# Rounding the quantised tiles on VectorE instead of GpSimd, with two buffers for the tile that the down product reads

### What is the reference?

```python
def fp4_quant_dequant(x):          # blocks of 16 along the last dim, E2M1 grid
    scale = max(max|xb| / 6, 1e-12)
    return _GRID[searchsorted(_MID, |xb / scale|)] * sign(xb) * scale
def fp4_linear(x, w): return fp4_quant_dequant(x) @ fp4_quant_dequant(w).T
...
# x: 4 batches x 512 rows x 128 channels; 16 heads of 8; hidden width 352; all f32
sa, ca, ga, sb, cb, gb = (silu(c) @ wmod).reshape(4, 6, 1, 128)   # ga, gb clamped away from 0
h = layernorm(x) * (1 + ca) + sa
x = x + ga * attention(h)          # qkv, rope, RMS norm of q and k, softmax, output product
h = layernorm(x) * (1 + cb) + sb
g, y = fp4_linear(h, w_gate), fp4_linear(h, w_up)
x = x + gb * fp4_linear(silu(g) * y, w_down)
```

### What does the change do?

VectorE does all of the quantising: the three steps of GpSimd's `quant_round` follow the scaling directly in one function `quantise`, for weights, h and the hidden tiles. The two slots between the two engines are gone. `hq` has two buffers, and the rounding of a hidden tile waits for the transpose of the tile two before it. GpSimd keeps the residual adds, the squares and the splits.

```diff
-        bscale = sb("bscale", [P, 2, WQ // QB])
+        bscale = sb("bscale", [P, WQ // QB])
...
-        qn = sb("qn", [P, 2, WQ])
-        qm = sb("qm", [P, 2, WQ])
+        qn = sb("qn", [P, WQ])
+        qm = sb("qm", [P, WQ])
...
-        hq = sb("hq", [P, NI * P])
+        hq = sb("hq", [P, 2, NI * P])
...
             def hq_turn(f, t):
-                    ins = pe.transpose(out_bank[:, n * P:(n + 1) * P], hq[:, n * P:(n + 1) * P], ident[:, :])
+                    ins = pe.transpose(out_bank[:, n * P:(n + 1) * P], hq[:, t % 2, n * P:(n + 1) * P], ident[:, :])
...
-            def quant_scale(src, blocks, count):
-
-                slot = count % 2
-                if count >= 2:
-                    dve.wait_ge(s_qb, count - 1)
+            def quantise(dst, src, blocks):
+
...
-                dve.tensor_scalar(qm[:, slot, 0:n], qm[:, slot, 0:n], 1.0, HALF_STEP, ALU.max, ALU.mult).then_inc(s_qa, 1)
+                link(dve.tensor_scalar(qm[:, 0:n], qm[:, 0:n], 1.0, HALF_STEP, ALU.max, ALU.mult))
+                link(dve.tensor_tensor(qr[:, 0:n], qn[:, 0:n], qm[:, 0:n], ALU.add))
+                link(dve.tensor_tensor(qr[:, 0:n], qr[:, 0:n], qm[:, 0:n], ALU.subtract))
+                dve.tensor_tensor(dst.rearrange("p (b k) -> p b k", k=QB), qr[:, 0:n].rearrange("p (b k) -> p b k", k=QB),
+                                  wide(bscale[:, 0:blocks]), ALU.mult).then_inc(s_qb, 1)
...
             def ffn_weight_scale(i):
-                quant_scale(ffn_rows[:, i * NI * P:(i + 1) * NI * P], NI * P // QB, i)
+                rows = ffn_rows[:, i * NI * P:(i + 1) * NI * P]
+                quantise(rows, rows, NI * P // QB)
...
             def xq_scale(j):
-                quant_scale(h2[:, t0 * C:(t0 + nt) * C], nt * NX, quant(j, "x"))
+                rows = h2[:, t0 * C:(t0 + nt) * C]
+                quantise(rows, rows, nt * NX)
...
-            def round_last(count):
...
             def hidden(f, t):
-                quant_scale(hid[:, :], NH, quant(f, t))
-                if (f, t) == (B - 1, T - 1):
-                    round_last(quant(f, t))
+                if T * f + t >= 2:
+                    dve.wait_ge(s_h_full, T * f + t - 1)
+                quantise(hq[:, t % 2, 0:I], hid[:, :], NH)
...
-            def quant_round(dst, blocks, count):
...
-                    for j in jobs_due(b, tick, XQ_ROUND):
-                        _, t0, nt = jobs[j]
-                        quant_round(xq[:, t0 * C:(t0 + nt) * C], nt * NX, quant(j, "x"))
-                    for f, t in tiles_due(b, tick, ROUND):
-                        if T * f + t:
-                            pool.wait_ge(s_h_full, T * f + t)
-                        if (f, t) != (B - 1, T - 1):
-                            quant_round(hq[:, 0:I], NH, quant(f, t))
...
-                    if b == 0 and tick in W_ROUND:
-                        i = W_ROUND.index(tick)
-                        quant_round(ffn_rows[:, i * NI * P:(i + 1) * NI * P], NI * P // QB, i)
```

More of the change, by code:

```diff
@@ L282, in adaln_block @@
         s_h2 = sem("h2_ready")
-        s_qa = sem("quant_scaled")
         s_qb = sem("quant_rounded")
@@ L959, in _ @@
             dve.memset(ones[:, :], 1.0).then_inc(s_ones, 1)
-            dve.memset(hq[:, :], 0.0)
+            dve.memset(hq[:, :, :], 0.0)
             dve.wait_ge(s_x[0], 16)
@@ L1114, in quant_scale @@
                 inverted = dve.reciprocal(brecip[:, 0:blocks], bshrunk[:, 0:blocks])
-                dve.tensor_scalar(bscale[:, slot, 0:blocks], amax[:, 0:blocks], 1.0 / 6.0, 1e-12, ALU.mult, ALU.max)
+                dve.tensor_scalar(bscale[:, 0:blocks], amax[:, 0:blocks], 1.0 / 6.0, 1e-12, ALU.mult, ALU.max)
                 link(inverted)
-                link(dve.tensor_tensor(qn[:, slot, 0:n].rearrange("p (b k) -> p b k", k=QB), s3,
+                link(dve.tensor_tensor(qn[:, 0:n].rearrange("p (b k) -> p b k", k=QB), s3,
                                        wide(brecip[:, 0:blocks]), ALU.mult))
-                link(dve.tensor_scalar(qm[:, slot, 0:n].bitcast(I32), qn[:, slot, 0:n].bitcast(I32), EXP_MASK, None,
-                                       ALU.bitwise_and))
-                dve.tensor_scalar(qm[:, slot, 0:n], qm[:, slot, 0:n], 1.0, HALF_STEP, ALU.max, ALU.mult).then_inc(s_qa, 1)
+                link(dve.tensor_scalar(qm[:, 0:n].bitcast(I32), qn[:, 0:n].bitcast(I32), EXP_MASK, None, ALU.bitwise_and))
+                link(dve.tensor_scalar(qm[:, 0:n], qm[:, 0:n], 1.0, HALF_STEP, ALU.max, ALU.mult))
[3 more added lines that the diff above has]
+                                  wide(bscale[:, 0:blocks]), ALU.mult).then_inc(s_qb, 1)
             def ffn_weight_scale(i):
```

### What did one profiled run look like?

The page is one execution under the profiler, slowest core; times in us unless marked ns, Lnnn a source line. Parts: engine busy times, 40 slices in busy tenths (PEclk is TensorE's granted clock), DMA queues, the critical chain, the costliest instruction groups (busy, mean ns, idle before and its releaser), DMA issues.

```text
span 314.1 us, 4458 instructions
## 1 busy us (share of the span) xinstructions
PE 235.3 (75%) x1485; PEld 100.6 (32%) x1485; DVE 203.8 (65%) x518; ACT 195.6 (62%) x297; POOL 106.3 (34%) x123
## 2 busy tenths in 40 slices
PE   8795988787388859778895798798959956642823
PEld 6352221121033312223331333254434523522522
DVE  4795146925926993637699956326954797889382
ACT  2338678777256756896884588959867963340510
POOL 2000012352622073213244474031443253465441
PEclk9979599999769998999999699979989989765765
DMA  7700000276400036620000446200000000000000
GB/s 190 190 0 3 0 2 1 83 136 175 81 0 0 2 86 130 145 44 4 0 0 13 132 74 164 56 11 0 10 0 10 3 9 0 8 18 0 19 8 17
DMA packets 18325, 14.34 MB, mean 46 GB/s; under 512 B 2478, under 2 KB 17776, under 8 KB 18288
## 3 DMA queue, kind: packets, MB, share of 16 engines
q1 hardware_dynamic: 16924, 13.82, 18.8%
q10 hardware_dynamic: 1376, 0.20, 0.4%
HBM read 8.25 MB, written 5.77 MB: 45 GB/s over the span
## 4 chain that ended last, share of the span: by engine, by line
PE 33%; DVE 29%; ACT 16%; issue 10%; DMA 4%; SPq 4%; POOL 3%; POOLq 0%; ACTq 0%; DVEq 0%
ACT probs L873 9%; PE ps_o L673 7%; PE scores L517 3%; PE scores L634 3%; DVE n L1194 3%; PE ps_t L693 3%; PE ps_o L683 3%; DVE qn L1117 2%; DVE hid L1232 2%; DVE amax L1111 2%; DVE hid L1231 2%; DVE n L1198 2%; DMA k_stack<-stack_scratch 2%; SPq L464 2%; DMA stack_scratch<-parts 2%
## 5 line engine op out<-in xcount | busy, mean ns | idle before, releaser
L873 ACT ACTIVATE probs<-scores 128x1024 f32<-128x1024 f32 x128 | 126.6, 1023 | 45.5 <-PE scores L634 37.9
L673 PE MATMUL ps_o<-probs,v_sb 128*32 128x512 f32 x384 | 54.9, 645 | 8.4 <-ACT oT L881 7.9
L634 PE MATMUL scores<-q_stack,k_stack 51*128 51x512 bf16 x192 | 35.1, 413 | 18.6 <-ACT probs L873 12.4
L1363 POOL TENSOR_TENSOR qr<-qn,qm 128x352 f32<-128x352 f32 (+3 forms) x23 | 23.3, 1015 | 45.3 <-DVE qm L1121 40.9
L1371 POOL TENSOR_TENSOR x<-ffn_out,x 128x128 f32<-128x128 f32 x16 | 7.8, 486 | 64.4 <-DVE ffn_out L1242 64.4
L634 PEld LDWEIGHTS scores<-q_stack,k_stack 51*128 51x128 bf16 x192 | 7.3, 95 | 52.5 <-ACT probs L873 32.0
L1332 POOL TENSOR_TENSOR rot_sq<-rot 128x512 f32<-128x512 f32 x6 | 6.2, 1040 | 52.6 <-DVE rot L1039 52.6
L1364 POOL TENSOR_TENSOR qr<-qr,qm 128x352 f32<-128x352 f32 (+3 forms) x23 | 23.1, 1005 | 1.8
L906 ACT ACTIVATE sig<-sig 128x352 f32<-128x352 f32 x16 | 7.9, 493 | 20.3 <-DVE sig L1215 20.3
L683 PE MATMUL ps_o<-probs,v_sb 128*32 128x256 f32 x256 | 18.8, 415 | 1.8 <-ACT oT L881 1.8
L747 PE MATMUL ps_f<-wd_T,hqT 128*128 128x128 f32 x90 | 17.6, 346 | 2.4 <-ACT hqT L887 2.1
(11 more groups left out here) (168 smaller groups left out, 459.0 us busy)
## 6 DMA issues: line engine op xcount, KB each, us to landing
stack_scratch<-parts SPq DMA_DIRECT2D x36, 128.0 KB, 2.3
q_stack<-stack_scratch SPq DMA_DIRECT2D x6, 384.0 KB, 5.6
k_stack<-stack_scratch SPq DMA_DIRECT2D x6, 384.0 KB, 5.6
x_sb<-in_L_attn_x SPq DMA_DIRECT2D x4, 256.0 KB, 6.8
out_dram<-x SPq DMA_DIRECT2D x16, 64.0 KB, 1.6
pick<-row_picks SPq DMA_DIRECT2D x1, 384.5 KB, 5.3
cos<-cos_rows SPq DMA_DIRECT2D x1, 256.0 KB, 4.1
sin<-sin_rows SPq DMA_DIRECT2D x1, 256.0 KB, 4.1
```

The costliest lines, as they stand in the source:

```text
L634: ins = pe.matmul(sc[:, j, i, :], head_rows(k_stack, b % 2, h, K_ROWS)[:, kt * P:(kt + 1) * P], head_rows(q_stack, b % 2, h, K_ROWS), star ...
L673: ins = pe.matmul(ps_o[32 * i:32 * i + 32, :], v_sb[:, b % 2, kt * H + 4 * g + i, :], probs[:, (2 * n + i // 2) % 4, i % 2, :], start=(kt ...
L873: act.activation(probs[:, n % 4], sc[:, j], ACT.Exp).then_inc(s_exp, 1)
L1363: link(pool.tensor_tensor(qr[:, 0:n], qn[:, slot, 0:n], qm[:, slot, 0:n], ALU.add))
```

### What were the times without the change?

| | |
|---|---|
| time, median of 3 runs (lowest to highest) | 316.07 us (313.71 to 316.73) |
| profiled execution: its time, its span | 315.92 us, 314.1 us |
| busy: TensorE, VectorE, ScalarE, GpSimd | 235.3, 203.8, 195.6, 106.3 us |
| VectorE busy at 85 to 150, 150 to 200, 200 to 262, 262 to 314 us | 62%, 74%, 65%, 70% |
| granted TensorE clock, 0 to 262 us and 262 to 314 us | 0.91 to 0.93 and 0.68 of full speed |
| shares of the chain that ended last | TensorE 33%, VectorE 29%, ScalarE 16%, issue 10%, DMA 4%, GpSimd 3% |

### What did the forecast say?

Until about 260 us the attention loop of TensorE and ScalarE was taken to bound the kernel, then one chain through VectorE. 316 - 7 (TensorE's stall) + 2.5 (last stretch) gave about 311.5 us, range 304 to 318.

### Did it help?

The kernel now needs 2.0% more time.

| | before | after |
|---|---|---|
| time, median (lowest to highest, 4 runs each) | 316.40 us (313.71 to 316.80) | 322.06 us (321.34 to 322.45) |
| ratio to before, 95% interval | | 1.0203 (1.0155 to 1.0251) |
| profiled execution, span | 314.1 us | 320.7 us |

The kernel became 2.0% slower; a gain of about 1.5% had been forecast. The profile after: first the busy times, TensorE's granted clock in 40 slices and the share of the chain by engine.

What follows compares the result with a forecast made beforehand.

Steps and rivals of the forecast that it cites:

- 7 us of TensorE's 14 us stall: At the transposes of quantised h: rounding on VectorE saves 1.7 us per full job, about 1 us per half, 7 us together.
- 1 us for each half: At TensorE's wait for h's transposes: each half job of h rounded on VectorE saves about 1 us.
- VectorE is slowed while GpSimd rounds: First four layer-norm steps: 2.69 us beside GpSimd's rounding, 1.06 alone; 1.6 us back in two jobs, roughly paying for hidden rounding.
- The last stretch: Hidden, gate, cap, sigmoid, next hidden in one chain: 0.5 us net a tile, twice more without overlap, last gains 1.1; about +2.5 us.
- The second buffer frees nothing on the chain: Second buffer of the quantised hidden tile: frees a wait that stood off the end chain; no saving counted.
- The slower side: VectorE's full queue delays gates and caps; 15 times 1.65 us, half on the path, outweighs the saving: 321 us; chance 0.15.

### Why was the prediction wrong?

**The main cause.** The time went up at the end of the program: of the 6.6 us by which the profiled execution grew, 5.5 us lie behind 248 us (65.9 to 71.4 us), where VectorE's steps are most of the chain to the end and the rounding now stands on it (VectorE's busy time there: 48.0 and 52.5 us). What was to pay for this did not come: attention, forecast to get about 5 us shorter, took 165.0 us before and 166.8 us after. What released TensorE and ScalarE next, after the quantised tile, came from VectorE too, out of the same in-order queue: the copy of the transposed h and the sigmoid's cap. For attention this is shown by taking these two out of the queue (the cap left out, the copy done by ScalarE): the rounding of h and the weights on VectorE then makes attention 3.8 us shorter (164.4 to 160.6 us). The whole change, 2.0% slower in place (ratio 1.0203), is then no slower than the kernel before with the same two steps taken out (0.994, good to about 0.8%). That the loss at the end has to do with these two steps is not shown: with both taken out, rounding h and the weights on VectorE still made that stretch 1.4 us longer (63.5 to 64.9 us; with both in place 65.9 to 68.0 us).

**The step that failed: 7 us of TensorE's 14 us stall.** The forecast took the 1.7 us that VectorE saves in rounding each full h, and 1 us for each half, straight off the time. The saving at the wait is real: TensorE's idle time before these transposes fell from 14.8 to 7.3 us. But the part of the change that rounds h and the weights on VectorE, alone, made the attention stretch no shorter (165.0 to 166.6 us) and the kernel 0.6% slower. At the first job TensorE transposed 2.0 us sooner, counted from the end of the scaling. It then waited 1.94 us for the copy of the result, its clock went from 2.4 to 1.2 GHz in that wait, and the next gate and up products started 1.3 us later than before. At the second job it transposed 2.5 us sooner, and the scores behind it started 0.6 us sooner, as ScalarE stood before a sigmoid whose cap VectorE finished only 0.6 us sooner. A wait's length was read as its worth, without following the engine to its next wait.

**Why VectorE's next steps came hardly earlier.** Before, GpSimd took 3.8 to 4.5 us to round h while VectorE went on, slowed, with the next batch's normalisation and the cap. After, VectorE rounds for 2.1 us and then does them at full speed. The two ways take it nearly as long: at the second job the cap ended 4.85 us behind the scaling in the kernel before and 4.28 us behind it in the changed one. The forecast counted GpSimd's 3.8 us as a wait and not as work done in parallel.

**VectorE is slowed while GpSimd rounds: right.** Four layer-norm steps that took 2.69 us beside GpSimd's rounding and 1.06 us alone took 1.27 us at the same two places after the change, and of 37.4 us of operations taken over only 14.8 us showed in VectorE's busy time. This agrees with the Trainium skill, "GPSIMD Engine Reference", section "Key points": GpSimd shares its interfaces to SBUF with VectorE, and they get in each other's way where a VectorE instruction has two SBUF inputs or is in a 2-port performance mode. With the hidden tiles alone on VectorE attention was 2.6 us shorter (165.0 to 162.4 us), somewhat more than the 2.1 us by which two executions of one program differed there; the forecast had this saving just pay for the rounding.

**The last stretch: the size per tile was right, the stretch was too short.** A tile was forecast to cost 0.5 us net where hidden, gate, cap, sigmoid and the next hidden form one chain. From one hidden tile to the next it took 6.54 and 6.55 us before, 7.04 and 7.20 us after. From 262 us to the end the forecast was 2.5 us and the traces show 3.1 us. But the chain begins earlier: between 248 and 262 us VectorE rounds a hidden tile, half of h and another hidden tile with hardly a pause, and the hidden tile behind them started 2.4 us later, which no term counted. The gain of 1 us for each half of h did not come either: before the change TensorE waited 0.65 us at the first half, for VectorE and not for GpSimd, and after it 2.34 us; at the second half the wait fell from 4.90 to 1.74 us, and the next one, for VectorE's gate, rose from 0.82 to 4.69 us.

**The second buffer frees nothing on the chain: not tested by itself.** The hidden tiles with both buffers, alone, were no different from before (1.0025, 0.9982 to 1.0069).

**The slower side.** The prediction named this way, a VectorE queue so full that gates and caps come late, at 321 us and 0.15; 322 us was measured. That the figure is so near is luck: it put 12.4 us of rounding (half of 15 times 1.65 us) on the path and kept the 7 us saved, where the traces show 5.5 us at the end and nothing saved in attention.

**What stays open.** The parts alone cost 0.6% and 0.3%, together 2.0%. The stretch from 248 us on adds up (2.1 and 3.4 us, together 5.5); attention does not (1.6 and -2.6 us, together 1.8), but there two executions of one program differ by 2.1 us. How much of the loss is TensorE's lower clock was not tried. From 83 us on its 1143 products, the same before and after, took 172.1 and 179.3 us, so that its idle time stayed the same in sum (58.8 and 58.9 us). The third job is like the first: the transposes came 1.4 us sooner, the granted clock from 231 to 240 us was 0.62 instead of 0.81, and the gate and up products at the end of it started 1.1 us later. Open, too, is which of cap and copy weighs more.

### What carries over to other kernels?

When a wait gets shorter, follow the waiting engine to its next wait and ask which queue releases that: if it is the queue that was just given more work, the saving is likely to be handed back. Work moved from a slow engine that ran in parallel to a fast one that others wait for is worth the difference only if nothing that they wait for stands behind it in the fast engine's queue. Here VectorE capped the sigmoid only after the rounding and the normalisation in front of it, and ScalarE waited 4.18 us for that cap while GpSimd stood idle. This agrees with the Trainium skill ("PSUM — Partial Sum Buffer", section "Engine vs sequencer instructions"), which calls the queues of ScalarE, VectorE and GpSimd strict FIFO. The larger lever was not the rounding at all: with the cap left out and the copy done by ScalarE, the kernel before took 311.15 us instead of about 315.5. And one trace of each kernel isn't enough for a stretch: where two executions of the same program differ by 2.1 us, a difference of 1.8 us says nothing.

### What did the runs show of the hardware?

VectorE got 22.6 us of its busy time back when 67 us of GpSimd's work went away; normalising steps of 0.67 us fell to 0.32 us (four in 2.69 and in 1.27 us). It is a large effect and it still did not decide the time: with the hidden tiles alone on VectorE the time was the same within the measurement (1.0025). The Trainium skill's "Perfetto Trace Analysis", section "Optimizing Scalar/DVE Operations", warns that moving work between GpSimd and VectorE might not help because they share an SBUF read port; the outcome agrees, though here the sharing was a reason for the move and not against it. GpSimd took 1.08 us for the cap of a 128x352 tile, VectorE 0.33 to 0.34 us where nothing ran beside it. TensorE's granted clock fell from 2.4 to 1.2 GHz in the 1.94 us wait at the first job and stayed there to 123 us: eight products that took 1.06 us at 114.19 us took 1.93 us at 121.17 us.
